# Transposing normalised rows by DMA from SBUF to SBUF instead of on TensorE

**Trace summary.** The page is one execution under the profiler, slowest core; times in us unless marked ns, Lnnn a source line. Parts: engine busy times, 40 slices in busy tenths (PEclk is TensorE's granted clock), DMA queues, the critical chain, the costliest instruction groups (busy, mean ns, idle before and its releaser), DMA issues.

```text
span 1525.0 us, 28523 instructions
## 1 busy us (share of the span) xinstructions
PE 1447.0 (95%) x9472; PEld 776.5 (51%) x9472; DVE 871.1 (57%) x1525; ACT 571.4 (37%) x1172; POOL 523.8 (34%) x422
## 2 busy tenths in 40 slices
PE   6899999999999999999879999999999999988778
PEld 3444444444444444444546566665666666655334
DVE  5778763333323333555767566666666666776763
ACT  4454442212221121232445544554554455444210
POOL 1232220000000000000666667667666666664420
PEclk9999999999999999999999999999999999999889
DMA  6100001000100000000266555455555555555002
GB/s 237 42 1 21 21 21 42 21 21 21 41 21 21 21 29 26 18 17 18 60 124 115 101 112 95 99 107 114 100 103 113 108 101 107 110 103 108 16 29 83
DMA packets 260093, 101.64 MB, mean 67 GB/s; under 512 B 250192, under 2 KB 250192, under 8 KB 260048
## 3 DMA queue, kind: packets, MB, share of 16 engines
q1 hardware_dynamic: 260048, 101.06, 30.0%
HBM read 34.97 MB, written 4.19 MB: 26 GB/s over the span
## 4 chain that ended last, share of the span: by engine, by line
PE 77%; issue 7%; POOL 6%; DVE 5%; ACT 3%; DMA 1%; SPq 0%; POOLq 0%; DVEq 0%; ACTq 0%
PE bank L343 26%; PE bank L345 25%; PE bank L344 25%; POOL p_hl L1347 2%; POOL r_cos L1327 2%; PE bank L374 1%; POOL ao_hl L1353 1%; DVE y_l L945 1%; ACT y_h L685 1%; POOL w_l L1333 1%; PE bank L481 1%; ACT p_e L786 1%; ACT w_h L775 1%; DVE stats L919 0%; DMA stage<-w_in 0%
## 5 line engine op out<-in xcount | busy, mean ns | idle before, releaser
L343 PE MATMUL bank<-yT_h,w_h 128*128 (+1 forms) x1040 | 398.1, 383 | 11.7 <-DVE u L1012 8.3
L345 PE MATMUL bank<-yT_h,w_l 128*128 (+1 forms) x1040 | 398.1, 383 | 0.0
L344 PE MATMUL bank<-yT_l,w_h 128*128 (+1 forms) x1040 | 398.0, 383 | 0.0
L1347 POOL TENSOR_TENSOR p_hl<-p_e,p_hl 128x512 f16<-128x512 f32 (+1 forms) x128 | 176.9, 1404 | 179.6 <-ACT p_hl L795 179.4
L1299 POOL TENSOR_TENSOR rstd<-var,minus_half 128x4 f32<-128x4 f32 x16 | 18.1, 1128 | 532.5 <-DVE var L927 532.3
L343 PEld LDWEIGHTS bank<-yT_h,w_h 128*128 (+1 forms) x1040 | 102.4, 98 | 131.9 <-issue 11.1
L345 PEld LDWEIGHTS bank<-yT_h,w_l 128*128 (+1 forms) x1040 | 102.5, 99 | 123.9 <-issue 4.2
L1062 DVE SCALAR_TENSOR_TENSOR gated<-bank,silu_g 128x512 f32<-128x512 f32 x64 | 44.2, 691 | 209.0 <-PE bank L345 208.7
L786 ACT ACTIVATE p_e<-bank,sneg 128x512 f32<-128x512 f32 (+3 forms) x256 | 131.3, 524 | 83.3 <-DVE sneg L1104 83.3
L975 DVE SCALAR_TENSOR_TENSOR x<-bank,x 128x512 f32 (+1 forms) x128 | 88.3, 690 | 129.1 <-PE bank L345 128.8
L344 PEld LDWEIGHTS bank<-yT_l,w_h 128*128 (+1 forms) x1040 | 102.4, 98 | 112.4 <-issue 3.9
(11 more groups left out here) (122 smaller groups left out, 2854.6 us busy)
## 6 DMA issues: line engine op xcount, KB each, us to landing
stage<-w_in SPq DMA_DIRECT2D x21, 768.0 KB, 4.4
stage<-w_in SPq DMA_DIRECT2D x20, 640.0 KB, 5.2
out<-x SPq DMA_DIRECT2D x4, 1024.0 KB, 4.3
x<-x_in SPq DMA_DIRECT2D x3, 1024.0 KB, 9.4
pT<-p_hl SPq DMA_TRANSPOSE x128, 3.7
x<-x_in SPq DMA_DIRECT2D x4, 256.0 KB, 3.7
aoT<-ao_hl SPq DMA_TRANSPOSE x64, 3.4
rope_c<-rope_in SPq DMA_DIRECT2D x1, 256.0 KB, 9.7
```

The source lines that it names most:

```text
L343: nc.tensor.matmul(dst, ah, bh, start=first, stop=False)
L344: nc.tensor.matmul(dst, ah, bl, start=False, stop=False)
L345: return nc.tensor.matmul(dst, al, bh, start=False, stop=last)
L1347: nc.gpsimd.tensor_tensor(pair[:, :, 1, :], p_e[:, e + lo:e + hi].rearrange("p (k c) -> p k c", c=P), pair[:, :, 0, :], ALU.subtract).then ...
```

**Timings so far.**

| What | Value |
|---|---|
| Median of three runs | 1522.22 us |
| Profiled execution: its own time, its span | 1526.8 us, 1525.0 us |
| Busy: TensorE, VectorE, ScalarE, GpSimd | 1447.0, 871.1, 571.4, 523.8 us |
| TensorE busy in the windows 60 to 247, 247 to 740, 740 to 1400, 1400 to 1525 us | 180.96 of 187, 489.43 of 493, 638.38 of 660, 97.81 of 125 us |
| Granted TensorE clock in these windows | 0.99, 1.00, 0.99, 0.86 |
| Copies out of PSUM, one: VectorE (26 in all), ScalarE (26 in all) | 684 ns (median), 1020 ns (mean) |
| DMA transposes of one row block there are now (12 of `y_h`, 12 of `y_l`): issue, from issue to landing | 1264 ns, 2.5 us (medians) |
| Weight chunks of 768 KB, from issue to landing | 4.4 us (median) |
| TensorE's waits ahead of the transposes: for `y_h` (1), for `yT_h` copies (3), for `y_l` (2) | 13.3, 11.1, 6.8 us |

**Reference program.**

```python
x = x + hgrn(_layernorm(x))      # three 512x512 projections, a scan over the rows, RMS norm, output projection
x = x + ffn(_layernorm(x))       # silu(x Wg) * (x Wu), hidden size 2048, then the down projection
x = x + attention(_layernorm(x)) # 16 query heads, 4 key/value heads of 128, rotary embedding, causal softmax
x = x + moe_lora(_layernorm(x))  # base projection and bias, 8 LoRA experts of rank 16, top 2 by a router
```

**Modification.** All LayerNorms but the first now go through `flip_y`: for each row block two DMA transposes, 8 for a LayerNorm. TensorE's transposes in the steps, and the copies of VectorE and ScalarE out of banks 6 and 7, are gone; only LayerNorm 0 keeps them (`transpose_first`, `ln_out_first`). TensorE waits for `y_flipped`, which counts all flips in order. ScalarE waits, before it writes `y_h` anew, until the flips of the LayerNorm before have landed. On SyncE the flips stand in one order with the weight chunks. VectorE's code changes as ScalarE's does.

```diff
@@ SyncE
-            later_chunk(HGRN_CHUNKS, CH_BIG)
-            with eng.Fori(HGRN_CHUNKS + 1, FIRST_ATT_CHUNK) as k:
-                later_chunk(k, CH_BIG)
-            with eng.Fori(FIRST_ATT_CHUNK, FIRST_ATT_CHUNK + 5) as k:
-                later_chunk(k, CH_ATT)
...
-            def flip_y(n, b, blocks):
+            def flip_y(n, b, blocks=range(NT)):
 
                 for t in blocks:
                     eng.wait_ge(ln_lo, NT * n + t + 1)
...
+            for b in range(B):
+                later_chunk(HGRN_CHUNKS + b, CH_BIG)
+                if b < B - 1:
+                    flip_y(first_ln(b + 1), b + 1)
+                flip_y(second_ln(b), b)
+            with eng.Fori(HGRN_CHUNKS + B, FIRST_ATT_CHUNK) as k:
+                later_chunk(k, CH_BIG)
+            later_chunk(FIRST_ATT_CHUNK, CH_ATT)
+            for b in range(B):
+                later_chunk(FIRST_ATT_CHUNK + 1 + b, CH_ATT)
+                if b < B - 1:
+                    flip_y(N_ATT + b, b)
...
             flip_ao(NKV * B - 1, 2)
             flip_ao(NKV * B - 1, 3)
+            flip_y(N_MIX + 2, 2)
+            flip_y(N_MIX + 3, 3)
@@ TensorE
             def yT_there(n):
-                need(pe, ln_outh, 2 * turned(n) + 2)
-                need(pe, ln_outl, 2 * turned(n) + 2)
...
+                if isinstance(n, int) and n == 0:
+                    pe.wait_ge(ln_outh, 2)
+                    pe.wait_ge(ln_outl, 2)
+                else:
+                    pe.wait_ge(y_flipped, 128 * n)
...
                     project(2 + c % 2, W_I + c * CH_BIG, P, b).then_inc(i_ready, 1)
-                    if ln is not None:
-                        transpose_ln(ln, (0,))
                     need(pe, u_done, J + c - 1)
                     if c == 0:
                         need(pe, ms_out, b)
                     project(4 + c % 2, W_G + c * CH_BIG, P, b).then_inc(g_ready, 1)
-                    if ln is not None:
-                        transpose_ln(ln, (1,))
...
-                if ln is not None:
-                    transpose_ln(ln, (0,))
                 pe.wait_ge(gated_lo, J + 2)
...
-            def att_end(ln):
+            def att_end():
                 last = NKV * B - 1
                 weigh_v(last, 2)
                 weigh_v(last, 3)
                 mix_begin()
-                pe.wait_ge(x_new, X_MIX - NT)
-                transpose_ln(ln)
-                yT_there(ln)
                 for t in range(NT):
                     att_back(last, t)
...
-                    if ln is not None and t >= 2:
-                        pe.wait_ge(gT_out, b + 1)
-                        transpose_ln(ln, (t - 2,))
                 pe.wait_ge(xa_lo, b + 1)
@@ ScalarE
             def ln_hi_part(n, b, blocks=range(NT)):
                 act.wait_ge(ln_shift, n + 1)
+                if isinstance(n, int) and n == 1:
+                    act.wait_ge(ln_T, 4)
+                elif not (isinstance(n, int) and n == 0):
+                    act.wait_ge(y_flipped, 128 * (n - 1))
                 for t in blocks:
...
                     gates(c)
-                    if ln is not None:
-                        ln_out(ln, ln_b, (0,))
                     if c:
                         sig_state(c - 1)
                     square_g(c)
```

More of the change, by code:

```diff
@@ L94, in first_ln @@
     return 0 if isinstance(b, int) and b == 0 else 2 * b - 1
-def turned(n):
-    return n - 3 if isinstance(n, int) and n >= 3 * B else n
 def second_ln(b):
@@ L362, in back, with transpose_first @@
                 return i
[L364 to L369, removed]
+            def transpose_first():
+                for r in range(2):
+                    pe.wait_ge(ln_hi, 2 * r + 2)
+                    pe.wait_ge(ln_lo, 2 * r + 2)
                     for bk, src, emptied in ((6, y_h, ln_outh), (7, y_l, ln_outl)):
-                        need(pe, emptied, 2 * m + r)
+                        need(pe, emptied, r)
                         for t in range(2):
@@ L378, in yT_there @@
             def yT_there(n):
-                need(pe, ln_outh, 2 * turned(n) + 2)
-                need(pe, ln_outl, 2 * turned(n) + 2)
-            def y_flip_there(k):
-                pe.wait_ge(y_flipped, 128 * k)
+                if isinstance(n, int) and n == 0:
[3 more added lines that the diff above has]
+                    pe.wait_ge(y_flipped, 128 * n)
             def hgrn_step(b):
@@ L391, in hgrn_step @@
                 for c in range(NC):
-                    ln = None if (c != 1 or first) and (c != 3 or last) else second_ln(b - 1) if c == 1 else first_ln(b + 1)
                     need(pe, x_new, NT * (b - 1) + 1 + c if c < 2 else 0)
@@ L430, in hgrn_step, with ffn_step @@
                             i.then_inc(out_ready, 1)
-            def ffn_step(it, ln):
+            def ffn_step(it):
                 b, J = it % B, NC * it
@@ L543, in att_step @@
                 if following:
-                    yT_there(N_ATT + (it + 1) % B if isinstance(it, int) and it < 2 else N_ATT + B - 2)
+                    yT_there(N_ATT + (it + 1) % B if isinstance(it, int) and it < 2 else N_ATT + B - 1)
                     pe.wait_ge(w_lo, FIRST_ATT_CHUNK + 4 * ((it + 1) // B) + 4)
@@ L554, in att_step @@
                 else:
-                    y_flip_there(2)
+                    yT_there(N_MIX)
                     pe.wait_ge(w_lo, N_CHUNKS)
@@ L594, in mix_route @@
             def mix_route(b):
[L596 to L601, removed]
+                yT_there(N_MIX + b)
                 need(pe, gate_step, 12 * b)
@@ L615, in mix_begin, with mix_step @@
                 mix_route(0)
-            def mix_step(b, ln):
+            def mix_step(b):
                 pe.wait_ge(gate_step, 12 * b + 12)
                 need(pe, gT_out, b)
-                yT_there(N_MIX + (2 if isinstance(b, int) and b == 0 else 3))
                 pe.wait_ge(x_new, X_MIX)
@@ L646, in _ @@
             pe.wait_ge(memset_done, 2)
-            transpose_ln(0)
+            transpose_first()
             hgrn_step(0)
@@ L651, in _ @@
             hgrn_step(B - 1)
[L652 to L656, removed]
+            ffn_step(0)
+            with pe.Fori(1, NQ * B) as it:
+                ffn_step(it)
             pe.wait_ge(table_in, 16 * 5)
@@ L660, in _ @@
             att_step(1)
-            y_flip_there(1)
             with pe.Fori(2, NKV * B - 1) as it:
@@ L664, in _ @@
             att_step(NKV * B - 1, following=False)
-            att_end(N_MIX + 2)
-            mix_step(0, N_MIX + 3)
+            att_end()
+            mix_step(0)
             with pe.Fori(1, B - 1) as b:
-                mix_step(b, None)
-            mix_step(B - 1, None)
+                mix_step(b)
+            mix_step(B - 1)
         @block.scalar
@@ L686, in ln_hi_part, with ln_out_first @@
                                          scale=rstd[:, t:t + 1], bias=shift[:, t:t + 1]).then_inc(ln_hi, 1)
[L688 to L693, removed]
+            def ln_out_first():
+                for r in range(2):
+                    act.wait_ge(ln_T, 2 * r + 2)
+                    nc.scalar.activation(yT_l[:, 0:NC * L].rearrange("p (c n) -> p c n", c=NC)[:, :, 2 * r * P:2 * (r + 1) * P],
                                          bank16[7].rearrange("p (c n) -> p c n", c=NC), ACT.Copy).then_inc(ln_outl, 1)
@@ L738, in hgrn_step @@
                             split_hi(k, k * CH_BIG, min(CH_BIG, U_HGRN - k * CH_BIG))
-                    if ln is not None:
-                        ln_out(ln, ln_b, (1,))
                     if c == 1 and not last:
@@ L746, in hgrn_step, with ffn_step @@
                 ln_hi_part(second_ln(b), b)
-            def ffn_step(it, ln, norm, finish=True):
+            def ffn_step(it, norm, finish=True):
                 b, J = it % B, NC * it
@@ L764, in ffn_step @@
                     hi(j - 1)
-                if ln is not None:
-                    ln_out(ln, (b + 3) % B, (0,))
                 hi(3)
-                if ln is not None:
-                    ln_out(ln, (b + 3) % B, (1,))
                 if norm and finish:
@@ L851, in att_end @@
                 ao_part(last, 3)
-                act.wait_ge(y_flipped, 128 * 3)
                 ln_hi_part(ln, 2)
-                ln_out(ln, 2)
                 mix_gates(0)
@@ L869, in mix_step @@
                     mix_gates(b + 1)
-                if ln is not None:
-                    ln_out(ln, 3)
             split_hi(0, 0, CH_BIG)
             ln_hi_part(0, 0)
-            ln_out(0, 0)
+            ln_out_first()
             split_hi(1, CH_BIG, CH_BIG)
@@ L881, in _ @@
             hgrn_step(B - 1)
[L882 to L888, removed]
+            with act.Fori(0, (NQ - 1) * B) as it:
+                ffn_step(it, False)
+            with act.Fori((NQ - 1) * B, NQ * B - 1) as it:
+                ffn_step(it, True)
+            ffn_step(NQ * B - 1, True, finish=False)
             att_begin()
@@ L893, in _ @@
                 att_step(it)
```

(15 more changed lines are left out.)

**After the run.** Faster: a run takes 1.1% less time than it did.

The changed kernel took 1506.03 us, the median of four runs (1502.62 to 1507.67), against 1522.2 us: a ratio of 0.9891, 95% interval 0.9873 to 0.9908, 16.2 us less. The profiled execution after took 1506.65 us (span 1504.8 us), the one before 1526.8 us (span 1525.0 us), which is 4.6 us above the median of before; so the 20.2 us between the two traces are more than the medians show.

A forecast was written before the change was run, and what follows sets the result against it. The prediction took TensorE to bound HGRN and most of the FFN, and a chain through VectorE the end. Gains of 9 + 7 - 4 + 7 = 19 us gave 1503 us, range 1493 to 1511.

The forecast's parts named there:

- HGRN: HGRN steps: 12 rounds of transposes go, 10.8 us of TensorE time, part swallowed by the wait for u; 9 us gained.
- the FFN: FFN steps: 8 rounds of transposes go, 7.2 us of TensorE time, nearly all on the path; 7 us gained.
- the end: Last stretch: VectorE's chain loses copies and waits for transposes, TensorE a wait for y_l; together about 7 us gained.
- The late weight chunk: First FFN step: tenth weight chunk queues behind the last HGRN LayerNorm's flips, there at about 234 us; some 4 us lost.
- Slower, about 1530 us: Flips delay a chunk in every FFN or HGRN step by some 4 us, gaps lower the clock; chance of slower 0.05.

**Why the prediction was right in its number, and which of its steps were not.**

The forecast was 1503 us (1493 to 1511), as 9 us from HGRN, 7 from the FFN, 7 from the end, less 4 for a weight chunk that comes late. It measured 1506.03 us against 1522.2. The main cause of what was measured is what the forecast named, work taken from TensorE, VectorE and ScalarE in HGRN, the FFN and the end. But one term was mis-sized, one had the wrong engine, and one effect was left out. The late chunk cost 6.8 us more than forecast, and the bias load, which now comes later and which the forecast did not mention, won 6.4 us: that these two nearly cancel is luck.

- **The late weight chunk: mis-sized, 4 us forecast, 10.8 us measured.** The forecast counted two flip issues between the last normalised block and the chunk. By its own figures ScalarE would have split the chunk 6.8 us later than before (234 against 227.2 us), and it gave no reason for taking 4 of them. But eight flips stand there, issued every 1.3 us, while the four blocks that they turn are made within 3.7 us, so the chunk was issued 8.2 us after the LayerNorm's end (225.19 - 217.03). ScalarE stood 12.85 us before the split of that chunk, TensorE 9.46 us behind it, and its granted clock over the step was 0.87 instead of 1.00. With the chunk issued ahead of the flips and nothing else changed, the kernel took 1495.19 us, 10.8 us less. This is the largest loss of the change.
- **The FFN: right.** Steps 13 to 15 became 5.3 us shorter for six rounds of 16 transposes (98.6 to 93.3 us), 0.9 us a round; with transposes that nobody reads put back on TensorE alone they took 98.5 us. In the first step the two rounds gave 1.7 us, seen once the chunk was on time.
- **HGRN: right in size, wrong in the engine.** From the first residual write of step 0 to that of step 3 the change saved 6.6 us (144.4 to 137.8), and 1.4 to 3.4 us more before it. The forecast's premise was that TensorE, busy for 97% of HGRN, bounds these steps; of its time a part would be swallowed by the wait for VectorE's `u`. ScalarE's copies ahead of that chain it named without a size, VectorE's not at all. Put back alone, the transposes cost 1.7 us of the 6.6, as TensorE mostly waited less for `u`. With the transposes and ScalarE's copies the stretch took 142.4 us, with the transposes and VectorE's copies 143.6 us, one run of each: it is mostly the copies, in order ahead of the chain that makes `u`, that held the steps up.
- **The end: its own terms about right, another one left out; 7 us forecast, 15.1 us between the two traces, some 11 us by the medians** (16.2 us less the 5.1 us that the traces gained ahead of it). With the bias load put ahead of the last flips, the end was 9.4 us shorter than before; 2.7 us of that lie in work that ran at a granted clock of 0.66 from 1413 to 1423 us in the profile of before, and took that much less at 1.00 in another kernel that has the same work there. Some 6.7 us are left for the transposes and copies. What the forecast did not see is that the bias load now stands behind the last eight flips, so GpSimd's additions no longer run while VectorE makes the last LayerNorm and the gates. With the load early again the kernel took 1512.4 us instead of 1506.03. And in the kernel before, a late bias load alone, with every transpose still on TensorE, gave 1509.42 us against a median of 1523.5. The two causes don't add: once the load is late, the end takes 104.6 us with transposes and 105.2 to 106.7 us without.
- **Slower, about 1530 us, by flips that delay a chunk in every FFN or HGRN step: did not happen.** Only the first FFN step waited. A later FFN step takes 31.1 us before and after, and the granted clock was 0.98 in both executions.

The stretches of the two traces add up to 20.3 us: 10.0 up to HGRN's last residual writes, -9.6 to those of the first FFN step, 5.3 for the last three FFN steps, -0.5 for the attention and 15.1 for the end. That is 4 us more than the medians differ by, because the profiled execution of before (1526.8 us) was at the upper end of what that kernel takes (1519.70 to 1526.78 us). The stretches ahead of the end agree within 0.7 us in another profile of the same code, so that excess is put to the end: 2.7 us of it is the stretch at the lower clock named above, and the cause of the rest stays open.

On the additions, the Trainium skill, page "SBUF — State Buffer", section "Who interferes with whom", says that a VectorE instruction with two SBUF inputs contends with a GpSimd instruction that reads SBUF, and that the second to issue waits. The trace agrees: `y_l`, two SBUF inputs, took 1.75 us beside the additions and 0.69 us without them. `y_full`, which reads one tensor from SBUF, went from 0.55 to 1.37 us as well, and `rank`, a reduction, kept its 0.42 us. The traces don't tell a full block from a share.

**What to carry to other kernels.**

Transfers that move to a queue take its order with them: look at what stood behind that point, here a weight chunk (10.8 us lost) and a bias load (6.4 us won that nobody had counted), and count the whole burst at its issue rate against the rate at which its data are made. A TensorE that is busy 97% of a stage can still have room, as here in HGRN, where 9 us of transposes put back cost 1.7 us; which engine sets the pace is told by putting one engine's work back, not by busy shares. Two waits that end at the same place need not be worth their sum: here a late load and the flips each shortened the end, and together no more than the late load alone.

**What the runs showed that was not expected.**

A row-block flip of 128x512 fp16 lands 2.5 us after its issue, yet holds SyncE's issue for 1.27 us, so eight of them take 10.7 us (214.09 to 224.76): the rate, not the latency, is what hurt.

Rolling the first twelve FFN steps into one loop on ScalarE (before, step 0 stood ahead of the loop) put the load of the function table into each of them:

```profile
L723 ACT ACT_TABLE_LOAD x12 | 15.4, 1283 | 0.2
```

Before there was one. The Trainium skill, page "ScalarE activation tables: per-element evaluation and per-set limits", section "Table sets in the compiler and the runtime", says that the loads are placed per block, and the trace agrees with one for each turn of the loop. They cost nothing here: FFN steps 1 to 12 take the same 373.8 us.

GpSimd's additions slowed VectorE's small operations more, in proportion, than its large ones: `equal`, 256 columns, went from 0.42 to 1.37 us, about the 1.46 us that one addition then took (23.29 us for 16), `y_l` from 0.69 to 1.75 us.
